# A reordered lead with dummy matmuls of graded width in an eight-core graph-attention kernel

## What was changed

Adjacency maxima are stored negated. Two of them now follow the last low part of projection block 0, where one did. ScalarE's adjacency exponentials are issued by halves: three ahead of the first layer's last steps (with an extra table load), one ahead of the projection, two per turn afterwards and one per turn from the third lead tile on. Projection matmuls start as soon as the first quarter of the block is ready. In the lead a maximum tile has 512 pairs and 330 single keys, where it had 422 and 510. The top of the adjacency maxima is found after lead tile 1, where it was tile 3; the last lead tile's pair maximum goes to the loop, and its shifted scores come ahead of it. The extra queries' maximum tile is the fifth, where it was the fourth, and their three products go from VectorE to GpSimd. Their weighted sums are split 2, 4, 5 tiles, where they were 5, 5, 1. The write-back of the maxima is issued between the stores of the staged projections, and the wait for those stores goes from the lead to tile 3 of the loop. Dummy matmuls follow 15 lead tiles: 4 of 512 columns, 5 of 256, 3 of 128, 3 of 256; there were 4 of 512 columns. Earlier groups of dummies change by a few columns.

```diff
 PAIRS = 422
+LEAD_PAIRS = BANK
...
 EXTRA_TILES = [(0, 5), (5, 10), (10, TILES)]
 VROW = H + 1
 LEAD = 4
+WARM_COLS = 4 * [BANK] + 5 * [2 * D] + 3 * [D] + 3 * [2 * D]
+EXTRA_SUMS = ((0, 2), (2, 6), (6, TILES))
 EXPS_AFTER = ((6,), (2, 5, 6))
-MAXIMA_AFTER = ((4,), (1, 3, 4))
+MAXIMA_AFTER = ((4, 4), (1, 3, 4))
 EARLY_MAXIMA = 3
-EXTRA_TURN = 3
+EARLY_HALVES = 3
+EARLY_SHIFTS = -(-EARLY_HALVES // 2)
+EXTRA_TURN = 4
+LATE_TILE = 3
 V_TURN = 9
...
-                place_neg_max(h)
+            store_qk(1)
+            store_v(1)
+            sp.wait_ge(neg_max_ready, 1)
+            place_neg_max(0)
+            store_qk(2)
+            sp.wait_ge(neg_max_ready, 2)
+            place_neg_max(1)
...
+            for c, (t0, t1) in enumerate(EXTRA_TILES):
+                pool.wait_ge(exp_done, c + 1)
+                part = probs_extra[A, t0:t1, :]
+                tt(part, part, adj[A, t0:t1, N - EXTRA:N], ALU.mult).then_inc(extra_probs, 1)
             for h in range(1, HEADS + 1):
                 for t in range(TILES):
                     if t == V_TURN and h < HEADS:
...
-                    ins = nc.scalar.activation(adj[A, t, cols], adj[A, t, cols], ACT.Exp, bias=adj_shift[A, t:t + 1], scale=2.0)
-                ins.then_inc(e_ready, 1)
-
+                cols = (slice(0, ADDED_AT), slice(EDGES[2], N))[part]
+                ins = nc.scalar.activation(adj[A, t, cols], adj[A, t, cols], ACT.Exp, bias=adj_shift[A, t:t + 1], scale=2.0)
+                if part:
+                    ins.then_inc(e_ready, 1)
...
+            exps = [0]
+
+            def next_exp(parts=2):
+                for _ in range(min(parts, 2 * TILES - exps[0])):
+                    exp_part(exps[0] // 2, exps[0] % 2)
+                    exps[0] += 1
 
             for b, t0, n in ROW_BANKS:
                 act.wait_ge(rows_turned, b + 1)
...
             load_table(ACT.Sqrt)
-            act.wait_ge(table_loaded, 2)
-
...
                 relu_diff(h, s)
-                if u < TILES:
-                    next_exp()
-                if u == TILES + 1:
-
-                    for i in range(len(STORES)):
-                        for w in range(3):
-                            act.wait_ge(qk_stored[i][w], 16)
+                next_exp(2 if u < 2 else 1)
+                if u == TILES + 2:
                     act.wait_ge(neg_top_ready, 1)
                     act.wait_ge(adj_max_ready, TILES)
-                    nc.scalar.activation(key_weight[A, :], adj_max[A, :], ACT.Exp, bias=neg_top[A], scale=2.0).then_inc(key_weight_ready, 1)
+                    nc.scalar.activation(key_weight[A, :], neg_adj_max[A, :], ACT.Exp, bias=neg_top[A], scale=-2.0).then_inc(key_weight_ready, 1)
                     for c, (t0, t1) in enumerate(EXTRA_TILES):
...
+                    if (h, i) == (1, LATE_TILE):
+                        for stored in qk_stored:
+                            for w in range(3):
+                                act.wait_ge(stored[w], 16)
...
+                stt(out=block_t[:, z, 0:MINE - 1], in0=block_t[:, 0, 1:MINE], scalar=carry_sb[:, z:z + 1],
+                    in1=block_t[:, z, 0:MINE - 1], op0=ALU.mult, op1=ALU.add).then_inc(blocks_ready, 1)
 
             def low_part(k, c):
...
                     low_part(k, c)
-                    if c in MAXIMA_AFTER[k]:
+                    for _ in range(MAXIMA_AFTER[k].count(c)):
                         next_maximum()
...
 
-                if u == 3:
+                if u == 1:
                     dve.wait_ge(adj_max_ready, TILES)
-                    nc.vector.reduce_max(top_max[A], adj_max[A], AX_X).then_inc(top_max_ready, 1)
+                    nc.vector.tensor_reduce(neg_row_top[A], neg_adj_max[A], AX_X, ALU.min).then_inc(row_top_ready, 1)
                 elif u == 5:
                     dve.wait_ge(top_turned, 1)
-                    nc.vector.tensor_reduce(top_one[:], adj_ps[0:1, 0:ROWS], AX_X, ALU.max, negate=True).then_inc(top_found, 1)
-                elif u == 7:
+                    nc.vector.tensor_reduce(top_one[:], adj_ps[0:1, 0:ROWS], AX_X, ALU.min).then_inc(top_found, 1)
+                elif u == EXTRA_TURN:
+                    join_parts(0)
+                elif u == 8:
                     dve.wait_ge(top_spread, 1)
...
                     single_maximum(h, s)
-                    pair_maximum(h, s)
+                    if (h, s) != FIRST_MAXIMA[-1]:
+                        pair_maximum(h, s)
...
 
             first_lead(1 + TILES, 2 + TILES)
 
+            first_lead(2 + TILES, len(FIRST_MAXIMA))
             dve.wait_ge(e_ready, TILES)
-            for c, (t0, t1) in enumerate(EXTRA_TILES):
-                dve.wait_ge(exp_done, c + 1)
-                part = probs_extra[A, t0:t1, :]
-                tt(part, part, adj[A, t0:t1, N - EXTRA:N], ALU.mult).then_inc(vec_probs, 1)
-            first_lead(2 + TILES, len(FIRST_MAXIMA))
...
-            pe.wait_ge(blocks_ready, 1)
+            warm(1)
+            warm(1, cols=D)
...
+            for c in range(2):
+                project(0, c, 0)
+            for c in range(5):
+                for z in range(1 if c < 2 else 0, Z):
+                    if c == 0:
+                        pe.wait_ge(blocks_ready, z + 1)
+                    ins = project(0, c, z)
+                ins.then_inc(proj_done, 1)
...
-                mm(diff_ps, max_queries(h, s, GROUPS[0]), pair_ops[h % 3][0:MAX_ROWS, :], start=True, stop=True).then_inc(diff_ready, 1)
+                mm(diff_ps, max_queries(h, s, GROUPS[0]), pair_ops[h % 3][0:MAX_ROWS, 0:pairs_of(m)], start=True, stop=True).then_inc(diff_ready, 1)
...
-                if c == 0:
+            def extra_sum(k):
+
+                if k == 0:
                     pe.wait_ge(v_weighted, 1)
-                pe.wait_ge(vec_probs, c + 1)
-                for t in range(*EXTRA_TILES[c]):
+                t0, t1 = EXTRA_SUMS[k]
+                pe.wait_ge(extra_probs, 1 + max(c for c, (first, _) in enumerate(EXTRA_TILES) if first < t1))
+                for t in range(t0, t1):
                     ins = mm(o_ps[0:VROW, 0:EXTRA], v_sb[0][0:ROWS, t * VROW:(t + 1) * VROW], probs_extra[0:ROWS, t, :],
                              start=t == 0, stop=t == TILES - 1)
-                if c == len(EXTRA_TILES) - 1:
+                if t1 == TILES:
                     ins.then_inc(tile_summed, 1)
 
             def turn_sums(i, p):
...
             for u, (h, s) in enumerate(FIRST_MAXIMA):
+                diff_scores(h, s)
+                single_scores(h, s)
                 if u == len(FIRST_MAXIMA) - 1:
-
-                    warm(WARM[5])
                     shifted_third(1, 0, 0)
                     shifted_third(1, 0, 1)
-                diff_scores(h, s)
-                single_scores(h, s)
-                even_scores(h, s)
-                if u < 4:
-                    warm(WARM[6])
+                else:
+                    even_scores(h, s)
+                if u < len(WARM_COLS):
+                    warm(1, o_ps[:] if u else adj_ps, WARM_COLS[u])
                 if u == TILES + 1:
                     extra_scores()
```

More of the change, by code:

```diff
@@ L96 @@
 MAX_ROWS = SCORE_ROWS - 1
-WARM = (4, 2, 9, 8, 2, 0, 1)
 LAG = 5
@@ L206, in build_block @@
         stage = []
-        for words in (in_ring(stage_words), ring[:, 0:stage_words]):
+        for words in (in_ring(stage_words), ring[:, LATE_TILE * N:LATE_TILE * N + stage_words]):
             halves = words.bitcast(F16)
@@ L338, in after_tile, with pairs_of @@
             return (ahead, s) if ahead <= HEADS else None
+        def pairs_of(m):
+            return LEAD_PAIRS if m < len(FIRST_MAXIMA) else PAIRS
         def max_ps(m):
             first = m <= TILES
-            return max_banks[m % 2 if first else 0], 2 if first or m == TILES + 1 else 1
+            n, a = pairs_of(m), t_ps if first and m % 2 else s_ps
+            return (a[:, 0, 0:n], a[:, 1, 0:n], a[:, 2, 0:N - 2 * n]), 2 if first or m == TILES + 1 else 1
         def pool_queries(h, i):
@@ L361, in pairs_beside, with placing @@
             before = tile_before(h, i)
-            return after_tile(*before) if before else None
+            return after_tile(*before) if before else FIRST_MAXIMA[-1]
         def quiet_before(h, i):
             return max(0, (h - 1) * TILES + i - QUIET)
+        def placing(h, g):
+            row = q_ops[h % 3][g + MAX_ROWS:g + SCORE_ROWS, :]
+            return (row[:, 0:ROWS * TILES], neg_max[h % 2][0:ROWS, :]) if h else (row[:, 0:EXTRA], neg_max[0][0:EXTRA, 0:1])
         MAXIMA = order_of_maxima()
@@ L387, in _, with load_keys @@
             sp.dma_start(earlier_sb[:], earlier).then_inc(wo_loaded, 16)
+            def load_keys(h, g):
+                b, first = h % 3, stream_at(h)
+                for r in (g, g + 2 * H):
+                    sp.dma_start(k_ops[b][r:r + 2 * H, 0:N], k_split[:, first:first + N]).then_inc(ops_loaded[b], 16)
             def load_operands(h):
@@ L399, in load_operands @@
```

(53 more changed lines are left out.)

98 lines of the change are left out of this document (39 added, 59 removed).

## The program it belongs to

```python
h = jnp.maximum(_layernorm(x, axis=-1), 0.0)
x = x + _L0_gnn_ref(h, adj, L0_gnn_weight, L0_gnn_bias)   # hyperbolic layer: adj @ xt, tanh, artanh
h = jnp.maximum(_layernorm(x, axis=-1), 0.0)
x = x + _L1_gnn_ref(h, adj, adj, ...)

# _L1_gnn_ref: x (1354, 128), 128 heads of width 8
q = (x @ Wq.T).reshape(d, n, h)
k = (x @ Wk.T).reshape(d, n, h)
v = (x @ Wv.T).reshape(d, n, h)
a = jnp.einsum('dnh,dmh->dnm', q, k) * scale
a = a + spatial_encoding + edge_encoding      # both are adj
a = jax.nn.softmax(a, axis=2)
out = jnp.einsum('dnm,dmh->dnh', a, v)
return out.reshape(n, h * d) @ Wo.T
```

## The kernel as it stood

| what | us |
|---|---|
| time, median of 3 runs (lowest to highest) | 413.07 (412.88 to 413.42) |
| the profiled execution, its own time | 413.43 |
| its span on the slowest core (all cores: 408.1 to 411.6) | 411.6 |
| TensorE (PE) busy | 394.1 (96%) |
| VectorE (DVE) busy | 379.3 (92%) |
| ScalarE (ACT) busy | 360.8 (88%) |
| GpSimd (POOL) busy | 346.1 (84%) |

### One profiled run, no edit

How to read it: one execution, slowest core, us unless ns; L and a number is a source line. 1 busy time by engine, 2 the same in 40 slices (tenths; PEclk the granted TensorE clock), 3 DMA queues, 4 the chain that set the end, 5 groups by cost and what they waited for, 6 DMA issues and landing times. The chain is left out here.

```text
span 411.6 us, 9385 instructions; the slowest of 8 cores (408.1 to 411.6 us)
## 1 busy us (share of the span) xinstructions
PE 394.1 (96%) x3181; PEld 160.8 (39%) x3181; DVE 379.3 (92%) x936; ACT 360.8 (88%) x628; POOL 346.1 (84%) x281
## 2 busy tenths in 40 slices
PE   7979996799999999999999999999999999999997
PEld 3756852243333333333333333333333333333344
DVE  5795789869999999999999999999999999999883
ACT  2744698659999999999999999999999999998881
POOL 5032278739999999999999999999999999999991
PEclk9979997559999999999999999999999999999999
DMA  6999135510101010101020110101010101010100
GB/s 192 295 330 320 40 89 120 122 38 5 40 12 37 11 39 12 38 10 45 6 47 17 33 30 19 37 13 38 13 37 11 39 11 37 12 43 15 33 2 10
DMA packets 25181, 23.66 MB, mean 57 GB/s; under 512 B 18703, under 2 KB 21817, under 8 KB 24622
## 3 DMA queue, kind: packets, MB, share of 16 engines
q1 hardware_dynamic: 25134, 23.06, 21.4%
HBM read 19.45 MB, written 3.51 MB: 56 GB/s over the span
## 5 line engine op out<-in xcount | busy, mean ns | idle before, releaser
L586 POOL TENSOR_TENSOR ring<-ring,adj_sb 124x722 f32<-124x722 f32 x176 | 302.8, 1738 | 15.3 <-ACT ring L772 9.8
L772 ACT ACTIVATE ring<-t_ps 124x842 f32<-124x842 f32 (+1 forms) x176 | 146.6, 833 | 1.0 <-PE t_ps L1283 0.7
L1298 PE MATMUL o_ps<-ring,v_sb 124*9 124x339 f32 (+4 forms) x1408 | 133.1, 450 | 1.1 <-DVE o_sb L1038 0.7
L1002 DVE TENSOR_REDUCE part_max<-s_ps 128x1 f32<-128x510 f32 x171 | 116.0, 679 | 2.7 <-PE s_ps L1242 2.7
L1270 PE MATMUL t_ps<-q_ops,k_ops 64*128 64x512 f16 (+1 forms) x440 | 101.6, 383 | 0.5 <-ACT ring L772 0.2
L1010 DVE CUSTOM_DVE_ANT_0 diff<-s_ps,diff 128x422 f32<-128x422 f32 x171 | 100.3, 586 | 0.9 <-PE s_ps L1251 0.5
L709 ACT ACTIVATE diff<-s_ps 128x422 f32<-128x422 f32 x171 | 89.5, 523 | 7.9 <-PE s_ps L1233 3.9
L1242 PE MATMUL s_ps<-k_ops,q_ops 63*128 63x510 f16 x171 | 74.5, 436 | 1.1 <-DVE part_max L1002 1.0
L1233 PE MATMUL s_ps<-pair_ops,q_ops 63*128 63x422 f16 x171 | 67.9, 397 | 0.6 <-ACT diff L709 0.6
L1251 PE MATMUL s_ps<-k_ops,q_ops 63*128 63x422 f16 x171 | 63.2, 370 | 0.2
L1031 DVE TENSOR_TENSOR ring<-s_ps,adj_sb 124x512 f32<-124x512 f32 x88 | 60.3, 685 | 2.0 <-ACT s_ps L777 1.7
(11 more groups left out here) (210 smaller groups left out, 353.9 us busy)
## 6 DMA issues: line engine op xcount, KB each, us to landing
adj_sb<-in_adj_t SPq DMA_DIRECT2D x2, 2708.0 KB, 24.3
k_ops<-k_split SPq DMA_DIRECT2D x68, 42.3 KB, 1.9
q_ops<-q_split SPq DMA_DIRECT2D x32, 84.6 KB, 2.4
adj_sb<-in_adj_t SPq DMA_DIRECT2D x1, 2031.0 KB, 33.2
ring<-in_wqk SPq DMA_DIRECT2D x1, 1024.0 KB, 11.5
ring<-in_adj_mine SPq DMA_DIRECT2D x1, 1001.0 KB, 9.6
v_sb<-v_rows SPq DMA_DIRECT2D x17, 47.6 KB
o_cols<-o_sb SPq DMA_DIRECT2D x45, 11.9 KB
```

What stands on the lines that cost most here:

```text
L586: tt(probs[t][A, cols], probs[t][A, cols], adj[A, t, cols], ALU.mult).then_inc(pool_probs, 1)
L772: nc.scalar.activation(probs[i][A, first:EDGES[2]], pair_ps[A, first:EDGES[2]], ACT.Exp, scale=SCALE).then_inc(exp_done, 1)
L1002: nc.vector.reduce_max(part_max[h % 2][:, s, 1:2], max_ps(m)[0][2], AX_X).then_inc(singles_maxed, 1)
L1298: ins = mm(o_ps[32 * c:32 * c + VROW, at:at + w], v_sb[b][0:ROWS, t * VROW:(t + 1) * VROW], probs[t][0:ROWS, c0:c0 + w], start=t == 0, sto ...
```

## Timing with the edit

New time over old: 0.9782, so faster.

The kernel after takes 403.96 us (median of 4 runs, 403.88 to 404.13) against 412.98 us for the kernel before in the same measurement (4 runs, 412.62 to 413.42). The ratio is 0.9782, with a 95% interval of 0.9764 to 0.9799: 9.0 us less. The profiled execution of after took 404.13 us; its slowest core spans 402.3 us, and all eight span 401.2 to 402.3. The medians further down are over all executions, while the ratios leave out four executions of changed kernels that ran slower on one die or as a whole (427.73, 414.92, 414.56 and 421.12 us); without these the medians 419.45, 404.71, 414.33 and 408.42 are 418.90, 404.28, 414.27 and 408.38.

A forecast was written before the change was run, and what follows sets the result against it. GpSimd's 176 products were taken to bound the kernel behind the lead. Gains of 4 + 2.3 + 1.2 less 1 for GpSimd's extra work made 6.5 us, giving 406.5 us, 8 times in 10 between 402.5 and 410.5.

The forecast's parts named there:

- three parts of the sum: Join of head 1's maxima 4 us earlier, join to first GpSimd product 2.3 less, later gaps 1.2 less; 1 us subtracted.
- What bounds the kernel: GpSimd's 176 loop products behind the lead, idle only 15.3 us, mostly before the first; moving that start sets the gain.
- The join of head 1's maxima 4 us sooner: In the lead and ahead: one maximum (1.55 us), narrower reductions (1.1), earlier projection and fewer waits (1 to 2); about 4 us.
- an earlier projection and fewer waits: Ahead of the join: projection starting earlier and fewer waits for ScalarE should give another 1 to 2 us.
- From the join to the first product, 2.3 us less but 1 us for GpSimd's extra work: Stretch falls from 7.8 to 5.5 us without VectorE's extra products and half clock; GpSimd's extra products cost 1 us.
- The gaps behind the first product, 1.2 us: Between GpSimd's first loop products: full clock removes 1 to 1.5 us of idle time, entered as 1.2.
- The clock: In the lead: TensorE's 2.26 us wait for the top maximum halved it; removing that and adding dummies keeps it full.
- The strongest way to the other side: In the lead: clock falls anyway, dummies of 5 us take 10; costs 8 against 6 gained, near 415; slower: 0.08.

## Afterwards

### Why the prediction was right, and where it was not

The forecast was faster, 406.5 us, within 402.5 to 410.5. The kernel took 403.96: the direction, the range and the engine that sets the end were right, and the gain came out at 9.0 us where 6.5 were added up. Each of the three parts of the sum came out larger than forecast.

**What bounds the kernel.** GpSimd's 176 products set the time once they run, so a change ahead of them is worth what it moves the first one and the gaps behind it. This held: the products are busy 302.8 and 302.6 us, the first starts 7.1 us sooner (87.20 to 80.15), and the idle time behind it is 2.0 us less. The forecast had most of the products' 15.3 us of idle time before the first one; it was 6.4 us, and 8.9 lay behind it.

**The join of head 1's maxima 4 us sooner.** It came 4.9 us sooner (79.43 to 74.54), 3.0 of it in the lead. There the sum was one maximum of 1.55 us and 1.1 us of narrower reductions. With that maximum put back the lead grew by 1.5 us at full clock, as its row says. With 422 pairs put back it grew by only 0.6. The other 1.9 us lie ahead of the lead and were put down to an earlier projection and fewer waits. This is the step that failed. On a typical core the stretch from the first layer's sum to the lead shrank by 0.6 us only; the rest is the slowest core, which did that sum at half clock in the kernel before, in 9.2 us where most cores took 6.2 (the slowest core of the kernel after came to it 1.9 us later, so that about 1.2 of these 3.0 us show). TensorE had stood idle 2.75 us ahead of it. With the earlier groups of dummies put back, two of eight cores lost their clock there again, and the time was 405.96 us, 1.8 more. The forecast did not read these groups at all.

**From the join to the first product, 2.3 us less but 1 us for GpSimd's extra work.** It was 2.2 us less, so the 1 us was not paid: GpSimd's 2.51 us of extra products fell into time in which it had stood idle. With them back on VectorE the lead was 0.7 us longer and the kernel took 405.56 us.

**The gaps behind the first product, 1.2 us.** They shrank by 2.0. With the eleven narrower dummies of the change left out the clock was at half there, and the stretch of the products was 1.6 us longer (median of the cores).

**The clock.** The forecast said that it halves because TensorE stands idle 2.26 us for the top maximum, and that without this wait and with dummies it holds. The clock held, but the reason given does not: this step came out right in part by luck. In the kernel before, two of eight cores had lost the clock 0.6 and 0.8 us before that wait began, with no wait above 0.34 us ahead of it in the lead. With the graded dummies put into the kernel before and that wait removed, the clock was lost on all eight cores and the time was 418.8 us against 413.1. In the kernel after, one maximum of 1.55 us put back into VectorE's lead (the top found one tile later with it) cost the clock on seven of eight cores, with no wait of TensorE above 0.65 us in the lead before it fell, and 414.3 us in all. With that maximum moved and the narrower dummies left out it was lost on all cores too. So the clock holds only with both, VectorE's shorter lead and the dummies; that the shorter lead does it by keeping TensorE supplied fits these runs but is not shown by itself.

**The strongest way to the other side.** It was that the clock falls all the same and the dummies, at twice their length, hold up the lead, near 415 us. It did not happen in this kernel, but it is real and near: that is the kernel with one maximum back, at 414.3. That the number agrees is partly luck. The forecast put the dummies at 5 us, 10 at half clock, a cost of 8 us against 6 gained elsewhere; in the timeline of the kernel after the eleven take 0.70 or 0.49 us each, 7.1 in all, and in the kernel with one maximum back they cost 5.3 us against 4.4 gained.

**The main cause.** The kernel is faster because VectorE has less to do ahead of GpSimd's first product and TensorE works there at the full clock, so that this product starts 7.1 us sooner and GpSimd waits 2.0 us less behind it. The measured 9.0 us are not a sum of independent parts. Everything but the eleven narrower dummies (matmuls whose results nothing uses), with the clock still lost in the lead, takes off 5.9 us: with these dummies left out the kernel took 407.09 us. Measured one at a time with the dummies in, the earlier groups of dummies are up to 1.8 of it, the extra products on GpSimd some 1.4 and the 512 pairs some 1.0, each with an interval that overlaps that of the kernel after; one adjacency maximum moved out of the lead is 1.5, measured without the dummies. The dummies then take off 3.1 more, with TensorE at 2.4 GHz through the lead, and they can do so only because that maximum is out of it: with it back in the lead the kernel took 414.33 us with the dummies and 408.42 without, so that they cost 5.3, and in the kernel before the graded dummies cost 5.9 us (419.45 us). Inside one execution of the kernel with that maximum back, the core that kept the clock took 23.6 us for the lead and 403.2 us in all, another that lost it 30.8 and 412.8; most of that difference is dummies that take longer, as at half clock without them the lead took 24.7.

The Trainium skill, page "TensorE: Matmul & The Clock Gate", section "Loop structure matters more than you think", contrasts a loop in which VectorE copies the result out of PSUM and the next matmuls follow immediately, which does not cost the clock, with one in which TensorE waits for a DMA ahead of every matmul, where the clock drops. Here the next matmuls at times cannot follow, as they need VectorE's result. In the first layer of the kernel before the slowest core's TensorE waited 2.75 us for VectorE, from 23.9 to 26.6 us, and the clock halved at 26.0, so a wait for VectorE went with the drop as the page has it for one for a DMA. In the lead the clock halved behind waits of 0.3 us as well.

What stays open is why one core keeps the clock and another does not at the same waits: TensorE was busy 3.76 us from 60 to 65 us on the core that kept it and 4.09 on one that lost it. The half exponentials, the projection by quarters, the order of the stores and the 2, 4, 5 split of the sums were not run alone; together with the single parts above they make up the 5.9 us, in shares that are not known.

### What to carry to other kernels

Dummy matmuls against a clock drop are a bet: here they were worth 3.1 us where the clock then held and cost 5.3 to 5.9 us where it fell all the same, as one of 256 columns then takes 1.22 us for 0.70. Shorten the waits first, add narrow dummies that fit into what is left, and look at every core's clock and span, not only at the slowest one's. Where one part of a change decides whether the others pay, undo it both with and without them; one removal alone would have priced the moved maximum at 10 us or at 1.5.

### What the runs showed of the hardware

GpSimd's tensor-scalar operations on 120 columns became faster by their form. The groups of the page or of the grouped view, before and then after (busy, mean ns | idle):

```profile
L552 POOL TENSOR_SCALAR adj_score<-adj_sb,adj_max 124x120 f32<-124x120 f32 x11 | 7.8, 708 | 1.1
...
L556 POOL TENSOR_SCALAR adj_sb<-adj_score 124x120 f16<-124x120 f32 x11 | 5.6, 513 | 0.9
L554 POOL TENSOR_SCALAR adj_score<-adj_score 124x120 f32<-124x120 f32 x11 | 5.6, 513 | 0.9
```

```profile
L576 POOL TENSOR_SCALAR adj_score<-adj_sb,neg_adj_max 124x120 f32<-124x120 f32 x11 | 4.0, 368 | 1.1
...
L580 POOL TENSOR_SCALAR adj_sb<-adj_score 124x120 f16<-124x120 f32 x11 | 3.2, 292 | 0.9
L578 POOL TENSOR_SCALAR adj_score<-adj_score 124x120 f32<-124x120 f32 x11 | 3.2, 288 | 0.9
```

The second and third pair differ in that a single operation (multiply, maximum) got a second one beside it (multiply by 1, minimum with 0): 513 ns became 292 and 288. The first went from subtract and multiply to add and multiply, 708 to 368 ns. The forms were not run alone, but shapes and types are the same. It did not move the time here, as GpSimd stood idle 6.5 us behind the splits in after.

The other finding is how small the waits are behind which the clock can halve. With one maximum back in the lead none was above 0.65 us on any of the eight cores in the lead before the fall, on one of them none above 0.30, and the clock fell on seven of eight. In the kernel before it fell ahead of the 2.1 us wait on two of eight cores, with 0.34 us as the longest wait in the lead until then. A long wait that stands beside a fall in one core's trace need not be its cause: the order of the two on the other cores tells.
